# Two tiles' first layers ahead of the last batch's transposes, and early counts taken one batch later, in a fused attention and mixture-of-experts kernel

### What is the reference?

```python
x = x + attention(layernorm(x))      # RoPE over the full channel dimension, causal, one head, T=256, C=128
# the feed-forward part, on layernorm(x), with 8 experts, hidden size 512
logits = x_flat @ Wr
w, ind = jax.lax.top_k(logits, 2)
w = jax.nn.softmax(w, axis=-1)
combine = jnp.einsum('tke,tk->te', jax.nn.one_hot(ind, 8, dtype=x.dtype), w)
for e in range(8):
    h = jax.nn.gelu(x_flat @ W1[e] + b1[e], approximate=False)
    out = out + combine[:, e, None] * (h @ W2[e] + b2[e])
x = x + out
```

### Which lines change?

- TensorE does `up` of tiles 0 and 1 after step 17, in front of step 18 (which holds the transposes, logits and positions of the last batch) and of the last counts. Its register loads for the 12 head experts move with them.
- The early counts are those in front of batch 12 instead of batch 11. Their matmul is done once, in step 15 (the `c` in `positions` is the batch), and no longer in every turn of the loop. VectorE copies them after the slots of batch 12, and the wait of TensorE's transposes for this copy moves to those of batch 13.
- The other 14 small operations of the early table stand between the parts of step 16 instead of in one block at the end of step 15. The loads of the first 6 tiles now wait for the scatters of 12 batches.
- The head steps of VectorE and GpSimd begin at step 0, where steps -2 and -1 had held nothing.

```diff
-EARLY, EARLY_BATCHES = 12, 11
+EARLY, EARLY_BATCHES = 12, 12
...
-        def attention_steps(eng, step, lead, lag):
+        def attention_steps(eng, step, lead, lag, left=0):
...
-            for c in range(first + AU * turns, B + lag):
+            for c in range(first + AU * turns, B + lag - left):
                 step(0, c)
...
-        def expert_steps(eng, step, prepare=lambda part, i: None):
-
-            got = prepare("head", 0)
-            for c in range(-2, EXPERT_HEAD):
+        def expert_steps(eng, step, prepare=lambda part, i: None, begun=0, got=None):
+
+            for c in range(begun, EXPERT_HEAD):
                 step(0, c, got)
...
-                if not isinstance(i, int):
+                if isinstance(i, int) and c == EARLY_BATCHES:
                     mm = nc.tensor.matmul(ps_early, ones_b, seen[:, par, 0, :], start=True, stop=True)
...
-            attention_steps(pe, step, 0, 3)
-
-
-            pe.wait_ge(seen_next_ok, B)
-            nc.tensor.matmul(ps_cnt, ones_b, seen[:, B % 2, 0, :], start=True, stop=True).then_inc(cnt_mm, 1)
-
+            attention_steps(pe, step, 0, 3, 1)
...
             pe.wait_ge(early, EARLY_STEPS)
-            expert_steps(pe, estep, lambda part, i: experts(pe, part, i))
+            head = experts(pe, "head", 0)
+            up(0, 0, head[0])
+            up(0, 1, head[1])
+            step(0, B + 2)
+            pe.wait_ge(seen_next_ok, B)
+            nc.tensor.matmul(ps_cnt, ones_b, seen[:, B % 2, 0, :], start=True, stop=True).then_inc(cnt_mm, 1)
+            expert_steps(pe, estep, lambda part, i: experts(pe, part, i), 2, head)
...
+            early_behind = {residual: early_tiles_of_expert, ln2_stats: early_tiles_up_to, top_experts: early_table_ends,
+                            one_hot: early_table_past, row_max: early_table_experts, rows_low: early_table_done,
+                            weight_first: early_table_tiles, slot_by_expert: early_table_rows}
...
-                if isinstance(i, int) and c == B - 1:
-                    early_counts()
-
...
                     if has(i, c + ahead, B):
                         part(i, c + ahead)
+                    if isinstance(i, int) and c == EARLY_BATCHES + 3 and part == slot_by_expert:
+                        early_counts()
+                    if isinstance(i, int) and c == EARLY_BATCHES + 4 and part in early_behind:
+                        early_behind[part]()
...
-                    if c == B - 1:
-                        early_table_ends()
-                        early_table_tiles()
-                        early_table_rows()
...
-            expert_steps(act, estep, lambda part, i: experts(act, part, i))
+            expert_steps(act, estep, lambda part, i: experts(act, part, i), 0, experts(act, "head", 0))
```

More of the change, by code:

```diff
@@ L986, in early_counts, with early_tiles_of_expert @@
                 nc.vector.tensor_copy(early_i[:], ps_early).then_inc(early, 1)
-            def early_table_ends():
+            def early_tiles_of_expert():
                 dve.wait_ge(early, 1)
@@ L991, in early_table_ends, with early_tiles_up_to @@
                                         ALU.logical_shift_right).then_inc(early, 1)
+            def early_tiles_up_to():
                 dve.wait_ge(early, 2)
@@ L995, in early_table_ends, with early_table_past @@
                                         ALU.mult).then_inc(early, 1)
+            def early_table_ends():
                 dve.wait_ge(early, 3)
                 nc.vector.tensor_reduce(early_ends[:], early_upto[:], AX.X, ALU.add).then_inc(early, 1)
-            def early_table_tiles():
+            def early_table_past():
                 tiles = cf_sb[:, CF_TILE:CF_TILE + EARLY]
@@ L1005, in early_table_tiles, with early_table_experts @@
                 nc.vector.tensor_scalar(early_capped[:], early_ends[:], float(EARLY), None, ALU.min).then_inc(early, 1)
+            def early_table_experts():
                 dve.wait_ge(early, 6)
@@ L1012, in early_table_tiles, with early_table_done @@
                                                in1=early_capped[:], op0=ALU.min, op1=ALU.subtract).then_inc(early, 1)
-            def early_table_rows():
+            def early_table_done():
                 dve.wait_ge(early, 9)
@@ L1018, in early_table_rows, with early_table_tiles @@
                 nc.vector.tensor_copy(head_experts[:], tile_expert[0:1, 0:EARLY]).then_inc(early, 1)
+            def early_table_tiles():
                 dve.wait_ge(early, 11)
@@ L1021, in early_table_rows @@
                                         ALU.subtract).then_inc(early, 1)
+            def early_table_rows():
                 dve.wait_ge(early, 14)
```

### What does the profiler show before the change?

One profiled execution on the slowest core, in us unless ns is written; L12 is line 12 of the kernel. 1 busy time (PEld: TensorE's weight loads), 2 busy tenths in 40 slices (PEclk: granted clock), 3 DMA queues, 4 the chain that ended last, 5 costly groups with the idle time before them and its releaser, 6 DMA issues.

```text
span 269.4 us, 8376 instructions
## 1 busy us (share of the span) xinstructions
PE 215.7 (80%) x2139; PEld 186.8 (69%) x2140; DVE 231.0 (86%) x979; ACT 172.0 (64%) x521; POOL 173.7 (64%) x172
## 2 busy tenths in 40 slices
PE   7676986888989896835389999999999999999400
PEld 2464875777878775734268999898998989999300
DVE  3989999999999999898829999988787887886682
ACT  2224875787878787643546777686776676776530
POOL 7423166777777777657753777778777777776630
PEclk9979999999999999975579999999999999999965
DMA  7999801111111111125564425736343443339777
GB/s 200 320 363 298 243 23 41 43 42 42 40 40 51 40 40 45 36 54 102 93 173 105 99 70 104 110 84 112 85 105 89 86 103 79 89 90 335 238 218 223
DMA packets 50761, 32.02 MB, mean 119 GB/s; under 512 B 35401, under 2 KB 43986, under 8 KB 50610
## 3 DMA queue, kind: packets, MB, share of 16 engines
q1 hardware_dynamic: 41536, 20.04, 30.7%
q0 software_dynamic: 4544, 9.48, 11.1%
q10 hardware_dynamic: 4658, 2.23, 2.9%
HBM read 13.00 MB, written 14.70 MB: 103 GB/s over the span
## 4 chain that ended last, share of the span: by engine, by line
PE 45%; DVE 27%; issue 10%; DMA 7%; POOL 4%; ACT 4%; SPq 1%; POOLq 1%; ACTq 0%; DVEq 0%
PE bank L683 5%; PE bank L685 5%; PE bank L684 5%; PE bank L708 5%; PE bank L529 4%; PE bank L707 4%; PE bank L709 4%; DMA ybuf<-ys,dest 4%; POOL ybuf L1486 3%; DVE nmax L803 3%; DVE x_sb L818 3%; ACT hid L1383 2%; DMA x_sb<-x 2%; DVE rope_a L788 2%; DVE st L752 2%
## 5 line engine op out<-in xcount | busy, mean ns | idle before, releaser
L1486 POOL DMA_INDIRECT ybuf<-ys,dest x78 | 84.9, 1088 | 34.5 <-issue 22.6
L1453 POOL DMA_INDIRECT slots<-rows,slot x64 | 65.9, 1029 | 26.4 <-issue 17.9
L1383 ACT ACTIVATE hid<-bank,b1c 128x256 f32<-128x256 f32 x156 | 61.1, 476 | 32.0 <-PE bank L685 26.9
L708 PE MATMUL bank<-whl,hhl 128*128 x312 | 57.9, 220 | 0.0
L709 PE MATMUL bank<-whl,hhl 128*128 x312 | 57.7, 219 | 0.0
L707 PE MATMUL bank<-whl,hhl 128*128 x312 | 57.6, 220 | 0.0
L1194 DVE SCALAR_TENSOR_TENSOR hhl<-hid,hhl 128x1024 f16<-128x1024 f32 x39 | 47.8, 1226 | 1.3
L683 PE MATMUL bank<-xtT,whl 128*128 128x256 f16 x156 | 43.3, 277 | 3.7 <-ACT hid L1383 2.5
L1192 DVE TENSOR_SCALAR hhl<-hid 128x1024 f16<-128x1024 f32 x39 | 28.2, 723 | 17.8 <-ACT hid L1383 17.8
L684 PE MATMUL bank<-xtT,whl 128*128 128x256 f16 x156 | 43.2, 277 | 0.0
L685 PE MATMUL bank<-xtT,whl 128*128 128x256 f16 x156 | 43.1, 276 | 0.0
(11 more groups left out here) (168 smaller groups left out, 497.3 us busy)
## 6 DMA issues: line engine op xcount, KB each, us to landing
wf<-w SPq DMA_DIRECT2D x1, 2048.0 KB, 9.6
wf<-ybuf SPq DMA_DIRECT2D x4, 512.0 KB, 5.8
wf<-ybuf SPq DMA_DIRECT2D x8, 256.0 KB, 3.8
out<-x_sb ACTq DMA_DIRECT2D x8, 256.0 KB, 2.6
ybuf<-ys,dest POOLq DMA_INDIRECT x78
pads<-padt SPq DMA_DIRECT2D x1, 1064.0 KB, 9.7
slots<-pads SPq DMA_DIRECT2D x8, 133.0 KB, 3.1
slots<-rows,slot POOLq DMA_INDIRECT x64, 2.4
```

The lines of the kernel that those rows point to most:

```text
L708: nc.tensor.matmul(ps, hh, lo, start=False, stop=False)
L1383: op = nc.scalar.activation(hid[:, c % 2, k, :], ps_h[c % 2][k], ACT.Gelu, bias=b1c[:, bass.ds(e, 1), k], scale=1.0 / (XS * WS))
L1453: nc.gpsimd.indirect_dma_start(slots, bass.IndirectOffsetOnAxis(slot[:, par, a, k:k + 1], 0), rows[:, par, a, :], None).then_inc(scat[par] ...
L1486: nc.gpsimd.indirect_dma_start(ybuf, bass.IndirectOffsetOnAxis(dest[:, c % EU, a:a + 1], 0), ys[:, c % 3, a, :], None).then_inc(st_y[c % E ...
```

### How long did it take before?

| | us |
|---|---|
| median of 3 runs | 273.62 |
| lowest, highest | 271.68, 273.75 |
| the profiled execution, own time | 271.33 |
| its span in the trace | 269.4 |

### Did it help?

The kernel now needs 1.2% less time.

| | before | after |
|---|---|---|
| median of 20 runs, us | 273.0 | 268.93 |
| ratio to before, 95% interval | | 0.9883 (0.9856 to 0.991) |
| span in the profiled execution, us | 269.4 | 266.5 |

The change makes the kernel 1.17% faster, 3.2 us of the 273.62 that the prediction started from. In a second set of runs the ratio was 0.9933 (0.9899 to 0.9966). The two intervals share 0.990 to 0.991, so whether the gain is over 1% is not certain.

The account below looks back on a forecast made before the run. From 118 to 140 us no engine is full: the last batches' chain across engines sets the time, with TensorE's clock near half. Gelu's 2.4 us less 0.8 gives 1.6 of 273.62: likeliest 272.0 us, range 269.4 to 274.2.

Parts of the forecast that it names:

- The counts' copy: VectorE, ahead of TensorE's transposes: the copy no longer stands in front of them, so 1.33 us of idle time goes.
- The spread table: VectorE's early table: spread out it still costs about 1.5 us, 0.6 ahead of the last row maxima; 0.8 us saved.
- The two tiles: TensorE before the last transposes: 1.22 us of register loads and 4.2 us of tiles; transposes about 1.5 us later.
- The first Gelu: ScalarE: no more 4.06 us wait for the two tiles; start about 136 instead of 138.35 us, gaining 2.4 us.
- ScalarE's register loads: ScalarE ahead of the first Gelu: they add to logits and the 1.28 us Gelu table; no separate size given.
- The low clock at the third tile: TensorE idles before the third tile and may do it at the low clock: 0.8 us taken off the gain.
- The sum: Whole kernel: 1.6 us less of 273.62; faster by over 1% 0.2, within 1% 0.73, slower 0.07.
- The strongest way to the other side: Both tiles at low clock or waiting for loads, transposes 3 us later, third tile slow: 275 us; slower given 0.07.

### Why the direction was right, the size half of it, and the reason for it only in part

Times from the mark are counted from TensorE's `positions` matmuls of batch 11 in step 14, just ahead of everything that the change touches. Those of batch 14, in step 17, are the last that TensorE does before the moved tiles. Tile 37 is the last but one of the 39.

**The main cause of the gain** is VectorE's share of the change: the early counts are copied where nothing waits for them, and the table's 14 small operations stand between other work. With these alone and TensorE's order put back, the kernel ran at 0.9909 of before (0.9866 to 0.9953), and its trace, counted from a common mark ahead of the change, ends 3.7 us earlier than before, 0.3 us more than with the whole change. The moved tiles alone gave 1.0055 (1.0012 to 1.0098), a small loss. So moving the two tiles adds nothing that the runs or traces show, as the kernel stands.

**The counts' copy** (forecast: 1.33 us of VectorE's idle time goes). Right: before, TensorE's transposes waited 1.35 us for the copy and after they don't, and the step around it took 7.49 us before and 6.07 after, 1.42 us less.

**The spread table** (forecast: 0.8 us saved of 2.1, as 1.5 us of work stay and little of it is in slack). Too small: positions of batch 14 came 1.46 us earlier by it (1.10 and 0.36 us), and putting the block back made them 1.52 to 1.54 us later. The forecast's 0.6 us of operations ahead of the last row maxima (VectorE's reduction that the softmax waits for) is what the trace shows. But the row maxima then came 1.6 us earlier, about the whole block of 2.1 us less these 0.6. The rest of the table behind them, about 0.9 us and not 0.3, delayed the positions by nothing that can be seen.

**The two tiles** (forecast: 4.2 us, half at the low clock, so transposes 1.5 us later than before). Too small: they took 5.09 us, all at the granted clock of 0.5, which is 1.2 GHz, from 126.53 to 131.62 us, and the transposes came 2.1 us later than before, counted from the mark. (The forecast's own terms, 1.22 us of register loads and 4.2 of tiles less the 1.57 of wait that they replace and the 2.1 of gain, add up to 1.75 and not 1.5. Of the 4.2 us, 2.8 were at the low clock, two thirds and not half.) The 4.2 us were no constant even at the old place: with TensorE's order put back the same tiles took 5.09 us. With the table in one block they took 4.24 and 4.47 us, as the clock rose within them, and with TensorE kept busy by spare matmuls 2.63 us. So their length is set by when the clock comes back. What sets that moment is open: they started 21.56 us after the mark with the whole change (5.09 us), 23.1 with the block (4.24 and 4.47) and 24.46 when moved alone (5.09 again).

**The first Gelu** (forecast: it stops waiting 4.06 us for TensorE and gains 2.4 us, of which the order is the reason). The size was not far off, 3.1 us from the common mark, in part by luck, and the reason was wrong. ScalarE's wait does vanish when the tiles move, but other waits take its place. Before, from the positions of batch 14 on, there stood in a row 1.57 us to the last transposes, 5.07 us to the counts' matmul, 1.41 us to the tile, mostly register loads, and 2.88 us to the first Gelu: 10.93 us. After, there are 1.44 us of mostly register loads, 5.09 us of two tiles, and 4.19 us from the transposes over logits and the Gelu table to the first Gelu: 10.72 us. The old order put one tile ahead of the first Gelu, the new one puts both ahead of the chain, and the table load of 1.28 us, hidden before in ScalarE's wait, is in the open. Moved alone, the tiles left the first Gelu where it was (33.88 us from the mark, against 33.93), though ScalarE's idle time in front of it was gone. The luck is in errors that cancel. The positions came 0.8 us earlier than forecast and the tiles took 0.9 us longer, but the stretch from the last transposes to the Gelu table load, which the forecast had taken over from before, shrank from 3.80 to 2.79 us. Of this, 0.6 us is the clock, which had come back by the end of the tiles, so that the logits took 0.61 us instead of 1.02; the other 0.4 is ScalarE's wait of 2.00 us for a scatter to land, which was gone.

**ScalarE's register loads** (forecast: they follow the Gelu table, in the open). Wrong: in the kernel after, the table load is at 134.41 us for 1.28, a short activation at 135.70 and the first Gelu at 135.81. There is no gap for loads, which on TensorE show as 1.24 us of issue. As the program has them between the short activation and the Gelu, they must have run under the table load. The error is small: with the transposes 1.5 us later, the stretches of before give 135.7 us, so the forecast of about 136 had left 0.3 us for the loads.

**The low clock at the third tile** (forecast: 0.8 us). Right in kind, too large: from the first Gelu to VectorE's split of tile 37 it took 107.21 us before and 107.56 with the moved tiles (107.62 with them alone), but 107.11 with them behind the counts and 107.05 with the spare matmuls, where the clock didn't fall at the seam. The loss is 0.35 to 0.5 us. With the table in one block it was less (107.16 and 107.24), as the clock came back sooner after the first Gelu (5.4 us in the second trace, against 6.1). With the tiles moved alone, tile 37 came 0.36 us later than before by it. Their ratio of 1.0055 is 1.5 us (0.3 to 2.7), and where the rest of it comes from, the trace, which ends no later than before, doesn't show.

**The sum.** The forecast of 1.6 us less against 273.62 was short of the 3.2 that the ratio of 0.9883 makes of it; by the ratio the kernel takes 270.4 us, inside the range, though the 268.93 us of the first set lie 0.5 us under its lower end. The outcome of that set, faster by over 1%, had been given 0.2; by the second set's 0.9933 it would be the one given 0.73. In the trace the split of tile 37 comes 2.7 us earlier than before, on the scale of the common mark, and another 0.7 us come behind it, just ahead of the last tile's Gelus, where ScalarE's wait for scatters to land was 1.57 us before and 0.84 after. With either half of the change alone and in both executions with the table in one block the stretch from tile 37 to the end was 23.0 to 23.4 us, against 23.8 before and 23.1 after; whether the change has a hand in these 0.7 us wasn't settled. Of the spread table, the traces say that it wins 0.2 to 0.5 us at tile 37 as long as the tiles are moved; the ratios side by side, 0.9933 and 0.9964, are too wide to show it.

**The strongest way to the other side** (both tiles wholly at the low clock, transposes 3 us later, the third tile slow too, 275 us) did occur as to the clock. The transposes came 2.1 us later and not 3, the third tile's share was 0.35 to 0.5 us, and the gain of the table and the counts was larger.

### What carries over to other kernels?

A long wait of one engine, removed by moving work ahead of its releaser, is no gain by itself: add up everything that then stands in a row, from a mark ahead of the change to one behind it, for both orders, with one tile against two and with what had been hidden in the wait. Small dependent operations of the engine that paces a pipeline are cheaper between its other work than in a block, above all behind the operation that the next engine waits for. And where a group of matmuls begins after TensorE has been idle, its duration in an old trace isn't a constant; it depends on when the clock comes back.

### What did the runs show of the hardware?

- The clock came back after different lengths of dense work. In the kernel before, tiles ran dense from 135.47 us and the clock rose at about 138.3, 2.8 us later; with the early counts and the table changed and TensorE's order as before, they ran dense from 134.94 and the clock rose at about 140.1, 5.2 us later. With the tiles moved they ran dense from 126.53 and no matmul of the two tiles (5.09 us) was at the full clock. The Trainium skill says of this ("TensorE: Matmul & The Clock Gate", "What's actually happening") that a hardware monitor gates the array's clock by how busy TensorE has lately been, and that the point of transition varies from run to run. The traces agree: the two kernels with the same order of TensorE's work had 2.8 and 5.2 us ahead of the rise, and there was a granted clock of 0.50 from 120 to 130 us, where TensorE was busy 2.96 and 3.67 of each 5 us, but 1.00 with the spare matmuls, with 3.29 and 4.54 of 5 us.

Windows of 120 to 130 us in the kernel after (time, then busy us of PE, PEld, DVE, ACT and POOL, granted clock, DMA share, GB/s):

```profile
120.00:125.00 5.00, 2.96 (x12) 2.46 (x12) 4.58 (x22) 1.70 (x7) 3.35 (x5) 0.50 0.47 95
125.00:130.00 5.00, 3.67 (x19) 2.62 (x20) 3.62 (x15) 0.88 (x2) 3.78 (x5) 0.50 0.50 100
```

The same windows with the spare matmuls:

```profile
120.00:125.00 5.00, 3.29 (x28) 2.54 (x27) 4.59 (x22) 1.48 (x6) 3.33 (x5) 1.00 0.43 86
125.00:130.00 5.00, 4.54 (x41) 3.73 (x41) 3.72 (x16) 1.18 (x4) 3.78 (x5) 1.00 0.66 108
```

- 85 spare matmuls, worth some 10 us of TensorE's time (an estimate from 12 of them in 1.47 us), cost nothing where the engine idled, and took the ratio to the kernel before from 0.9883 (0.9856 to 0.991) to 0.9782 (0.971 to 0.9853). They didn't help in steps 16 and 17 (positions of batch 14 at 20.14 us from the mark with them, 20.12 without), where VectorE paces the work, but from the two tiles on.
- The Gelu table load took 1.28 us in every trace. The Trainium skill ("ScalarE: Activation LUTs", "What ACT_TABLE_LOAD costs") gives about 1283 ns, and the trace agrees. What varied is whether it was hidden.
